# A two-layer decoder: copies of probabilities before exponentials, low-rank products on two row groups, a causal mask added by TensorE

## The edit

ScalarE copies both banks of transposed probabilities and only then does the two exponentials of the following unit; before, one exponential stood ahead of the first copy and the other between the copies. For heads of 16 the mask is added in PSUM by a product of a bf16 identity with a bf16 mask, accumulated on the scores; VectorE then takes maximum and difference straight from PSUM, and its addition goes. The low-rank factor and its input are held twice, at partitions 0 and 32, and the products of the two score banks alternate between the two copies. Smaller: one more load of the factor, one more ScalarE copy in each of four low-rank steps, two VectorE conversions at the start.

```diff
@@ ScalarE
             def exponential(unit, i):
                 n = 2 * unit.n + i
-                if unit.task.kind == HD16:
-                    act.wait_ge(s_sub, 2 * unit.kbd + i + 1)
-                else:
-                    act.wait_ge(by_dve["sc"], unit.b.sc[i].dve)
+                act.wait_ge(by_dve["sc"], unit.b.sc[i].dve)
...
-                    exponential(unit, 0)
                     if unit.exp_late:
                         late = unit
                     else:
+                        exponential(unit, 0)
                         exponential(unit, 1)
                 if st.kind == "T":
...
                         act.activation(dst, src, ACT.Copy).then_inc(by_act["tr"], 1)
-                        if late:
-                            exponential(late, 1)
-                            late = None
+                    if late:
+                        exponential(late, 0)
+                        exponential(late, 1)
+                        late = None
@@ VectorE
-                        if kind == HD16:
-                            dve.tensor_tensor(blocked(e, 8), blocked(ps[:, :], 8),
-                                              causal[:, :].unsqueeze(1).to_broadcast([P, 8, SEQ]),
-                                              ALU.add).then_inc(by_dve["sc"], 1)
...
-                            return
@@ TensorE
-                            ins = pe.matmul(ps[:, :], QT[:, b, 2 * i:2 * i + 2, :],
-                                            Kbd[:, unit.kbd % 2, :], start=True, stop=True)
+                            pe.matmul(ps[:, :], QT[:, b, 2 * i:2 * i + 2, :],
+                                      Kbd[:, unit.kbd % 2, :], start=True, stop=False)
+                            ins = pe.matmul(ps[:, :], ident_h[:, :],
+                                            causal_b[:, :].unsqueeze(1).to_broadcast([P, 8, SEQ]),
+                                            start=False, stop=True)
...
-                    for i2, u in enumerate(st.sc):
-                        ps = take("sc", u)
-                        for e in range(2):
-                            at = task.group * GT + (2 * i2 + e) * P
-                            ins = pe.matmul(ps[:, e * ROW:(e + 1) * ROW], zT[:, at:at + P],
-                                            c2_sb[:, sub * ROW:(sub + 1) * ROW], start=True, stop=True)
-                        ins.then_inc(full["sc"], 1)
+                    ps = [take("sc", u) for u in st.sc]
+                    for e in range(2):
+                        for r in range(2):
+                            at = task.group * GT + (2 * r + e) * P
+                            ins = pe.matmul(ps[r][:, e * ROW:(e + 1) * ROW], zT[r][:, at:at + P],
+                                            c2_sb[r][:, sub * ROW:(sub + 1) * ROW], start=True, stop=True)
+                            if e:
+                                ins.then_inc(full["sc"], 1)
```

More of the change, by code:

```diff
@@ L500, in decoder_kernel @@
         rope16 = sb("rope16", [P, 2, SEQ])
+        causal_b = sb("causal_b", [P, SEQ], BF16)
+        ident_h = sb("ident_h", [P, P], BF16)
         small = sb("small", [P, 152])
@@ L535, in decoder_kernel @@
         VBf = VB[:, :, :].rearrange("p a n -> p (a n)")
-        zT = AUX[0:RANK, 0:TOK]
+        zT = [AUX[32 * r:32 * r + RANK, 0:TOK] for r in range(2)]
         chosen = QTf[:, 0:1024].bitcast(BF16).rearrange("p (r i n) -> p r i n", r=2, i=TILES)
@@ L545, in decoder_kernel @@
         c1_sb = Ef[:, 128:192].rearrange("p (c n) -> p c n", c=KC)
-        c2_sb = Ef[0:RANK, 192:192 + INTER]
+        c2_sb = [Ef[32 * r:32 * r + RANK, 192:192 + INTER] for r in range(2)]
         silu = PTf.rearrange("p (r c n) -> p r c n", r=2, c=2)
@@ L619, in decoder_kernel @@
         s_swap = sem("swapped_halves")
+        s_cb = sem("causal_mask_in_bf16")
         s_swsin = sem("swapped_times_sin")
@@ L625, in decoder_kernel @@
         s_pred = sem("mask_applied")
-        s_sub = sem("max_subtracted")
         s_exp = sem("exp_done")
@@ L807, in _ @@
                     sp.dma_start(c1_sb, c1T.rearrange("(c p) n -> p c n", p=P)).then_inc(s_fc, 16)
-                    sp.dma_start(c2_sb, c2T).then_inc(s_fc, 16)
+                    for r in range(2):
+                        sp.dma_start(c2_sb[r], c2T).then_inc(s_fc, 16)
                 done = None
@@ L956, in _ @@
                     act.wait_ge(full["pp"], u.n + 1)
-                    act.activation(zT[:, st.group * GT:(st.group + 1) * GT], bank("pp", u)[0:RANK, :],
-                                   ACT.Copy).then_inc(by_act["pp"], 1)
+                    cols = slice(st.group * GT, (st.group + 1) * GT)
+                    act.activation(zT[0][:, cols], bank("pp", u)[0:RANK, :], ACT.Copy)
+                    act.activation(zT[1][:, cols], bank("pp", u)[0:RANK, :], ACT.Copy).then_inc(by_act["pp"], 1)
                 if st.kind == "A":
@@ L1101, in _ @@
             dve.wait_ge(s_init, 3)
+            dve.tensor_copy(causal_b[:, :], causal[:, :]).then_inc(s_cb, 1)
+            dve.tensor_copy(ident_h[:, :], ident[:, :]).then_inc(s_cb, 1)
             chain = [0]
@@ L1166, in _ @@
                     dve.tensor_copy(ident_b, ident[:, :]).then_inc(s_fcb, 1)
-                    dve.wait_ge(s_fc, 48)
+                    dve.wait_ge(s_fc, 64)
                     dve.tensor_copy(ties, ties_f).then_inc(s_fcb, 1)
@@ L1426, in _ @@
                             pe.wait_ge(s_kbd, unit.kbd + 1)
+                            pe.wait_ge(s_cb, 2)
                             b = unit.i
-                            ins = pe.matmul(ps[:, :], QT[:, b, 2 * i:2 * i + 2, :],
-                                            Kbd[:, unit.kbd % 2, :], start=True, stop=True)
+                            pe.matmul(ps[:, :], QT[:, b, 2 * i:2 * i + 2, :],
[3 more added lines that the diff above has]
+                                            start=False, stop=True)
                         elif task.kind == CROSS0:
@@ L1506, in _ @@
                 if st.kind == "Z":
-                    pe.wait_ge(s_fc, 48)
+                    pe.wait_ge(s_fc, 64)
                     pe.wait_ge(s_fcb, 2)
@@ L1661 @@
         lay(f"const_{n}", v)
-    nc = _bacc.Bacc("TRN2", target_bir_lowering=False, num_devices=1)
+    nc = _bacc.Bacc("TRN2", target_bir_lowering=False, num_devices=1, dynamic_dma_scratch_size=1024)
     d = {n: nc.dram_tensor(n, v.shape, mybir.dt.from_np(v.dtype), kind="ExternalInput").ap() for n, v in arrays.items()}
```

## The computation

```python
# self-attention: 32 heads of 16, 8 key/value heads, rotary positions
scores = einsum('bhqd,bhkd->bhqk', qr, kr) / sqrt(16)
attn = softmax(where(causal, scores, -inf))
out = einsum('bhqk,bhkd->bhqd', attn, v) @ Wo
...
# feed-forward 0: a low-rank product picks one of each 32 inner columns
inter = xf @ c1_w.T @ c2_w.T              # rank 16, 1792 columns
idx = argmax(inter.reshape(-1, 56, 32), -1) + arange(0, 1792, 32)
h = relu(einsum('bkm,bm->bk', w1[idx], xf))
out = einsum('bk,bkm->bm', h, w2t[idx])
```

## Baseline

| what | value |
|---|---|
| time, median of 3 runs | 3858.37 us (3856.16 to 3859.7) |
| the profiled execution's own time | 3857.21 us |
| its span | 3855.4 us |
| busy TensorE (matmul) | 3691.8 us, 96% |
| busy VectorE | 2028.7 us, 53% |
| busy ScalarE | 951.4 us, 25% |
| busy GpSimd | 942.0 us, 24% |
| stretch 0 to 370 us (first heads of 16): TensorE busy | 313.46 us |
| stretch 2160 to 2500 us (second heads of 16): TensorE busy | 291.71 us |

### Profiler output for the unedited kernel

One profiled execution on the slowest core, in us unless ns is written; L12 is line 12 of the kernel. 1 busy time (PEld: TensorE's weight loads), 2 busy tenths in 40 slices (PEclk: granted clock), 3 DMA queues, 4 the chain that ended last, 5 costly groups with the idle time before them and its releaser, 6 DMA issues. The chain is left out here.

```text
span 3855.4 us, 38601 instructions
## 1 busy us (share of the span) xinstructions
PE 3691.8 (96%) x14365; PEld 2028.6 (53%) x14392; DVE 2028.7 (53%) x3331; ACT 951.4 (25%) x1946; POOL 942.0 (24%) x844
## 2 busy tenths in 40 slices
PE   7898999999999999999999988899999999999998
PEld 5554555555555555544444555556665655444443
DVE  6885322322322322333444578845554356999995
ACT  3443322222222222211000144422222322000000
POOL 4454433333333333300000145401011010000000
PEclk9999999999999999999999999999999999999999
DMA  4000000000000000100000100010000000111111
GB/s 174 28 1 21 18 23 6 28 1 28 1 28 28 1 28 1 28 19 11 12 22 11 48 1 12 1 48 12 21 12 27 6 6 17 31 35 33 33 27 44
DMA packets 83542, 89.63 MB, mean 23 GB/s; under 512 B 28304, under 2 KB 59408, under 8 KB 82720
## 3 DMA queue, kind: packets, MB, share of 16 engines
q1 hardware_dynamic: 83360, 87.16, 7.4%
HBM read 82.96 MB, written 4.19 MB: 23 GB/s over the span
## 5 line engine op out<-in xcount | busy, mean ns | idle before, releaser
L1364 PE MATMUL pp<-HT,W 128*128 128x512 f32 (+2 forms) x3904 | 1330.1, 493 | 29.4 <-DMA HT<-x_T 13.9
L1364 PEld LDWEIGHTS pp<-HT,W 128*128 128x128 f32 (+1 forms) x3904 | 632.4, 191 | 626.4 <-issue 609.0
L1364 PE MATMUL ou<-W,OT 128*128 128x512 f32 x1920 | 852.2, 595 | 10.4 <-DVE X L1279 9.6
L1364 PEld LDWEIGHTS ou<-W,OT 128*128 128x128 f32 x1920 | 355.0, 190 | 436.8 <-issue 399.8
L902 POOL TENSOR_TENSOR E<-E,small 128x512 f32<-128x512 f32 x256 | 264.4, 1054 | 1104.6 <-DVE small L1262 1104.6
L1279 DVE TENSOR_TENSOR X<-X,ou 128x512 f32<-128x512 f32 x448 | 303.3, 680 | 433.7 <-PE ou L1364 433.1
L874 POOL TENSOR_TENSOR SW<-SW,AUX 128x512 f32<-128x512 f32 x160 | 203.4, 1271 | 553.3 <-ACT SW L933 553.2
L1190 DVE TENSOR_TENSOR QT<-pp,AUX 128x512 f32<-128x512 f32 x128 | 88.5, 691 | 427.1 <-ACT SW L933 427.1
L941 ACT ACTIVATE E<-E 128x512 f32<-128x512 f32 x256 | 161.2, 630 | 613.9 <-DVE E L1252 352.0
L932 ACT ACTIVATE SW<-pp 64x512 f32<-64x512 f32 x224 | 122.6, 547 | 731.3 <-PE pp L1364 730.3
L1364 PEld LDWEIGHTS pp<-W,HT 128*128 128x128 f32 x2304 | 267.4, 192 | 17.0 <-issue 15.8
(11 more groups left out here) (103 smaller groups left out, 3711.0 us busy)
## 6 DMA issues: line engine op xcount, KB each, us to landing
W<-cross_q SPq DMA_DIRECT2D x8, 1024.0 KB, 5.5
W<-cross_o SPq DMA_DIRECT2D x8, 1024.0 KB, 8.5
HT<-x_T SPq DMA_DIRECT2D x4, 1024.0 KB, 11.8
X<-x_tok SPq DMA_DIRECT2D x4, 1024.0 KB, 15.0
HT<-ctx_T SPq DMA_DIRECT2D x4, 1024.0 KB, 15.8
HT<-ctx_T SPq DMA_DIRECT2D x16, 256.0 KB, 4.6
out<-X SPq DMA_DIRECT2D x4, 1024.0 KB, 4.3
W<-w1T SPq DMA_DIRECT2D x7, 512.0 KB, 4.1
```

The costliest lines, as they stand in the source:

```text
L1364: ins = pe.matmul(ps, lhsT, rhs, start=i == 0, stop=i == len(pairs) - 1)
```

## Forecast, written ahead of the run

TensorE was taken to bound the kernel, busy 96% of the span. 3858 - 58 (waits) + 28 (mask passes) - 24 (low-rank pairs) = 3804 us, put at 3802 for less clock loss; range 3775 to 3832.

## Measured

The kernel now needs 2.3% less time.

The changed kernel takes 3769.91 us (median of four runs, 3767.35 to 3772.26) against 3859.03 us (3856.16 to 3862.68): a ratio of 0.977, 95% interval 0.9758 to 0.9783.

What follows compares the result with a forecast made beforehand.

Steps and rivals of the forecast that it cites:

- TensorE is the bound, its waits stand in front of the value products, and about 58 of 71 us of waiting go: Heads of 16: TensorE idles 60.8 us before value products, 10.6 us before norm transposes; some 58 of 71 us go.
- The copies ahead of the exponentials take those waits away: Heads of 16: both copies done about 1.3 us after the transposes, under the output product; some 58 us go.
- VectorE loses its addition but was not the bound, so its loss is put at nothing: Score banks: VectorE loses its addition, no gain counted; banks are freed two operations later, which spare time covers.
- 128 mask passes cost 28 us on TensorE: Heads of 16: one bf16 pass of 512 columns per score bank, 128 x 0.22 = 28 us added on TensorE.
- The clock: a guess of 2 us: Whole kernel: a steadier TensorE may draw a little less clock loss, so 3802 instead of 3804 us.
- Low-rank pairs on two row groups overlap, -24 us: First feed-forward stage: pairs on rows 0 and 32 overlap, eight records 1.13 instead of 1.99 us, 28 x 0.86 = 24 us.
- On the slower side: the waits only move to the transposes, as the probabilities come later: Heads of 16: 60.8 us of waiting moves to transposes, row groups don't overlap, masks add 28: 3886 us; slower 0.05.

## Afterwards

### Why the prediction was right in direction and too small

The main cause of the measured 89 us: in the stages with heads of 16, taking the mask addition off VectorE freed TensorE of its waits, and with the waits went most of TensorE's stretches at half clock. With the mask on TensorE and the old copy order those two stages fell from 718.1 to 665.7 us. With the new copy order and the mask still on VectorE they fell only to 687.7 us. With both, the change itself, they took 656.8 us. The new order is thus worth 30.4 us alone and 8.9 us beside the mask; the mask part is worth 52.4 us alone and 30.9 us beside the new order. They overlap, since both break the same chain. The mask part alone took TensorE's idle time there from 105.4 to 55.2 us, the new order alone to 87.7 us. The rest of the gain is feed-forward 0, 478.8 to 456.0 us. In the list below, clock loss is the time that TensorE, while busy, lost to a granted clock below full speed.

- *TensorE is the bound, its waits stand in front of the value products, and about 58 of 71 us of waiting go.* Right in size, and in part by luck: its idle time in the two stages fell by 59.9 us, from 105.4 to 45.5 us, but the forecast credited all of it to the order of the copies, and that alone took 17.7 us.
- *The copies ahead of the exponentials take those waits away.* Only half the cause. When the changed kernel was given the old order back it took 3781.0 us, 11 us more than the whole change. The exponentials stood in front of the copies, but what the exponentials waited for was VectorE. With the new order and the mask still on VectorE the waits for the copies did fall, from 71.4 to 17.1 us, but three other waits grew by 29.5 us.
- *VectorE loses its addition but was not the bound, so its loss is put at nothing.* This is the step that failed in the reasoning. Its 53% of the span is an average. In the two stages it was busy 519.8 of 718.1 us, and after each set of norms its queue ran late: in one unit of the kernel before, four normalisations took 3.75 us, the score operations ended at 236.57 us, and TensorE, which waits for ScalarE, which waits for them, stood idle for 3.76 us. With the mask back on VectorE and the new order kept, the kernel took 3803.4 us; without any mask (that part of the computation left out) 3752.5 us. The addition on VectorE thus costs 51 us, mostly as 37.4 us of TensorE's idle time in the two stages (87.7 against 50.3) and 13.0 us of clock loss.
- *128 mask passes cost 28 us on TensorE.* Right for TensorE: one delays the next product by 0.21 us, and leaving them out took 26.1 us off its busy time. In the kernel's time it is 17 us: 4.8 us of the difference return as waiting, and the 4 us that are left are no more than what runs of one kernel differ by (3767.35 to 3772.26 us for the changed one). Against the 51 us of the addition it is a good exchange; the prediction counted it as a loss of 28 us that only the copies would pay for.
- *The clock: a guess of 2 us.* This is the mis-sized term, and nearly the whole miss in the number. In the kernel before, TensorE lost 33.8 us of its busy time in the two stages to stretches at the lower clock; after the change 6.2 us, all in the first 60 us. That is 27.6 us where 2 were forecast, and the sum then closes: -59.9 idle, -27.6 clock, +27 for the mask passes, -22.8 in feed-forward 0 and -1 elsewhere make -84, against -85.0 in the spans of the two profiled executions (the forecast's own terms make -56). That the clock follows the waits was tested by itself: the kernel before with 111 useless products in TensorE's waits, and none of the waits' reasons removed, ran in 3839.9 instead of 3858.9 us, with a clock loss of 9.5 us instead of 33.8.
- *Low-rank pairs on two row groups overlap, -24 us.* Right: eight records take 1.13 us where they took 1.99 us, and the stage gave 22.8 us.
- *On the slower side: the waits only move to the transposes, as the probabilities come later.* With VectorE relieved it did not happen: the transposes wait 2.3 us for normalised probabilities, where the kernel before had 3.6 us. With the new order and the mask left on VectorE it happened in part: 19.4 us.

Why the waits cost more than their length can be seen in one place of the kernel before. After 3.76 us without work TensorE ran at 0.50 of its clock for over 4 us, fully busy. Each of the six waits of that length was followed by a stretch at the lower level, some of them shorter; these stretches hold 13.0 of the 33.8 us of clock loss. No length of a wait can be read from this as a limit: shorter waits close together were followed by such stretches too, as one of 0.78 us and one of 1.55 us with 0.64 us of work between them, after which the clock stood at 0.50 from 100 to 102 us. The Trainium skill, in "TensorE: Matmul & The Clock Gate", section "What's actually happening", says that the throttled state is the default and that activity releases it; the filled waits agree, since useless activity held the clock at 1.00 in the same place. Its section "HAM oscillation — how this bites in real kernels" reckons the penalty as the throttled time times the missing share of the clock; the clock losses above are reckoned likewise, over the time in which TensorE was busy.

### What to carry to other kernels

Read an engine's share where the waits are, not over the span, and follow a wait through every in-order queue behind it: the engine named as releaser may itself stand behind another. Moving work to the busiest engine can pay if it takes that work out of the chain that this engine waits for; here mask passes that cost 17 us on TensorE replaced an addition on VectorE that cost 51 us. And price an idle stretch of TensorE at more than its length, if the granted clock of the windows behind it is below 1.

### What the runs showed of the hardware

Useless products made a kernel faster: 111 of them, of 256 float32 columns each and 53.2 us busy in all, took 19 us off the time, as they lay in waits and kept the granted clock up (clock loss 9.5 us instead of 33.8 in the two stages).

Two products with 16 rows each, at partitions 0 and 32 and into different banks, ran as well side by side as two with 64 rows at 0 and 64: 1.13 us for eight records in both cases. In the kernel before, the work behind such a group starts here:

```profile
1872.76 3.70 PE L1364 MATMUL pp<-HT,W 128*128 128x512 f32 x8
```

From one group's start to the next work that is 1.92 us before (1870.84 to 1872.76 us) and 1.06 us after (1818.22 to 1819.28 us), a factor of 1.8 for a pair. The Trainium skill, in "TensorE: Matmul & The Clock Gate", section "Part 3: Packing small matmuls", gives a speedup of 3.07 for four tiles of 32 rows and 512 columns, and describes such products as running concurrently in the array. No run here has four; the records of the pair, which take no longer than those on row halves, agree with products that run side by side.
